# Cross outputs of a decoder layer in three split terms, with the gate products and the last chunk's attention output reordered

### Which function is being tuned?

```
Q, K, V = xh @ Wh, kh @ Wh, vh @ Wh                # 2 heads of 128; k = v = context
scores = einsum('bshe,bthe->bhst', Q, K) / sqrt(hd)
masked = scores * Dn[None]                         # decay masks
A = max(abs(masked.sum(axis=0)), 1.0)              # one matrix for all 16 batch entries
O = einsum('hst,bthe->bshe', A, V).reshape(b, s, dim)
Y = groupnorm(O) * gn_gamma + gn_beta
x = x + (relu(x1n @ wg_w) * Y) @ wo_w
```

### What was edited?

The cross output of a chunk becomes three fp32r terms: `aT` and the values are both held as a high and a low part (`aT` in the buffers of `gram`, the values in `v_split` and in buffers that have become free). ScalarE writes the high part (`whole_hi`, `bank_hi`), VectorE the low (`values_lo`): for the early chunks in passes 2 to 4, for the others in the last stretch. Chunk 0's value products move from the start into pass 0, and five dummy products stand where they were; the context of chunks 0 to 2 is loaded at once, later. The last chunk's attention output is turned, split, multiplied with `wout`, added and given its norm statistics by halves (one batch entry each). Of the gate products (`features(..., wg, ...)`) of chunks 2 to 7, four (4 to 7) now stand behind the first cross outputs, where one (7) did.

```diff
-            sp.dma_start(const_sb[:, 3 * D:4 * D], const_in[:, 3 * D:4 * D]).then_inc(ld_wh, 16)
-            sp.dma_start(v_all[:, 0, :, :], ctx_in[0]).then_inc(ld_ctx0, 16)
+            load_wqkv(2, ld_wv)
             sp.dma_start(tiles(x_all[:, 1, :]), x_dram[:, 1]).then_inc(ld_x1, 16)
...
+            def whole_hi(c, copied):
+                act.wait_ge(va_sb, copied)
+                whole = v_early[c][:, :, :] if c < len(v_early) else v_all[:, c, :, :]
+                act.activation(v_pair(c)[0], whole, ACT.Copy).then_inc(vs_hi, 1)
+
+            def bank_hi(c, bank):
+                act.wait_ge(vx_ps, VALUE_ORDER.index(c) + 1)
+                act.activation(v_pair(c)[0], halves(bank), ACT.Copy).then_inc(vs_hi, 1)
+
             def attention(i):
+                if 2 <= i < 2 + len(v_early):
+                    whole_hi(i - 2, i - 1)
...
+            def values_lo(c, whole):
+                hi, lo = v_pair(c)
+                dve.wait_ge(vs_hi, SPLIT_ORDER.index(c) + 1)
+                dve.tensor_tensor(lo, whole, hi.bitcast(F32), ALU.subtract).then_inc(vs_lo, 1)
...
                 v_out(i + 1, g_bank[1])
+                if 2 <= i < 2 + len(v_early):
+                    values_lo(i - 2, v_early[i - 2][:, :, :])
...
-            dve.tensor_scalar(aT[:, :, :].rearrange("p k n -> p (k n)"), dabs[:, :], 1.0, None,
-                              ALU.max).then_inc(aT_sb, 1)
+            dve.tensor_scalar(flat_aT[0], dabs, 1.0, None, ALU.max).then_inc(aT_hi, 1)
+            dve.wait_ge(aT_hi, 1)
+            dve.scalar_tensor_tensor(out=flat_aT[1], in0=dabs, scalar=1.0, in1=flat_aT[0].bitcast(F32),
+                                     op0=ALU.max, op1=ALU.subtract).then_inc(aT_lo, 1)
...
             def cross_out(c, bank):
-                v = v_early[c][:, :, :] if c < len(v_early) else v_all[:, c]
-                for h in range(KT):
-                    mm = pe.matmul(bank[:, :].rearrange("p (t h e) -> p t h e", t=TPC, h=KT)[:, :, h, :],
-                                   aT[:, h, :], v[:, h, :], start=True, stop=True)
+                v = v_pair(c)
+                split_lo(c)
+                for an, vn in ((0, 0), (0, 1), (1, 0)):
+                    if c == 0 and an == 1:
+                        pe.wait_ge(aT_lo, 1)
+                    for h in range(KT):
+                        mm = pe.matmul(bank[:, :].rearrange("p (t h e) -> p t h e", t=TPC, h=KT)[:, :, h, :],
+                                       aT[an][:, h, :], v[vn][:, h, :], start=(an == vn == h == 0), stop=(an == 1),
+                                       skip_group_check=True)
...
-                if i == 1:
-                    pe.wait_ge(q_sb, 3)
-                    cross_values(2, g_bank[0])
+                if i < 2:
+                    pe.wait_ge(q_sb, i + 2)
+                    if i == 0:
+                        pe.wait_ge(ld_ctx0, 16)
+                    cross_values(2 * i, g_bank[0])
                 turn_probs(i, 2)
...
             turn(g_bank[0], hn, hT_ps)
-            pe.wait_ge(ld_wh, 16)
-            pe.wait_ge(ld_ctx0, 16)
-            cross_values(0, o_bank)
+            stay_awake(FILL, o_bank)
...
+            split_lo(4)
+            attention_half(0, g_bank[0])
             pe.wait_ge(x1n_sb, 14)
             turn(u_bank[2], x1n, x1nT_ps)
-            features(u_bank[3], wg, 0, x1nT_of(3), w_ps)
-            pe.wait_ge(vd_sb, 1)
-            attention_turn(g_bank[0])
-            pe.wait_ge(x1nT_lo, 7)
-            cross_queries(6, u_bank[1])
-            cross_scores(5)
-            pe.wait_ge(vd_sb, 2)
+            cross_values(5, u_bank[3])
+            attention_half(1, u_bank[0])
+            split_lo(7)
             pe.wait_ge(attT_hi, 8)
-            tokens(both(o_bank), attT, wout, D, 0, y_ps, (attT_lo, 8))
-            pe.wait_ge(w_sb, 3)
-            features(u_bank[0], wg, 0, x1nT_of(4), w_ps)
-            cross_values(5, u_bank[2])
-            pe.wait_ge(att_sb, 16)
-            features(g_bank[1], wg, 0, x1nT_of(5), w_ps)
+            tokens([(o_bank, 0)], attT, wout, D, 0, y_ps, (attT_lo, 8), of=(0,))
+            pe.wait_ge(attT_hi, 9)
+            tokens([(o_bank, 0), (g_bank[1], 0)], attT, wout, D, 0, y_ps, (attT_lo, 9), of=(1,))
+            pe.wait_ge(x1nT_hi, 7)
+            cross_queries(6, u_bank[1], (x1nT_lo, 7))
+            features(g_bank[0], wg, 0, x1nT_of(2), w_ps)
+            cross_scores(6)
             pe.wait_ge(x1n_sb, 16)
-            turn(g_bank[0], x1n, x1nT_ps)
-            cross_scores(6)
+            turn(u_bank[2], x1n, x1nT_ps)
+            split_lo(5)
+            cross_values(6, u_bank[3])
             pe.wait_ge(xf_sb, 1)
             last_cross_scores()
-            pe.wait_ge(w_sb, 4)
-            cross_values(6, u_bank[3])
-            pe.wait_ge(w_sb, 5)
-            features(u_bank[0], wg, 0, x1nT_of(6), w_ps)
-            pe.wait_ge(aT_sb, 1)
+            features(u_bank[0], wg, 0, x1nT_of(3), w_ps)
+            pe.wait_ge(aT_hi, 1)
             pe.wait_ge(x1_sb, 8)
             cross_out(0, o_bank)
             cross_out(1, u_bank[1])
-            pe.wait_ge(va_sb, 6)
-            pe.wait_ge(x1nT_lo, 8)
-            features(u_bank[3], wg, 0, x1nT_of(7), w_ps)
+            pe.wait_ge(w_sb, 3)
+            features(g_bank[0], wg, 0, x1nT_of(4), w_ps)
+            split_lo(6)
+            features(u_bank[3], wg, 0, x1nT_of(5), w_ps)
             cross_out(2, c_bank)
             pe.wait_ge(on_sb, 2)
             turn(u_bank[2], on[0], yT_ps)
             cross_out(3, o_bank)
+            pe.wait_ge(w_sb, 4)
+            features(u_bank[0], wg, 0, x1nT_of(6), w_ps)
...
             tokens(both(g_bank[1]), zT[0], wo, D, 0, z_ps, (zTd_lo, 1))
+            pe.wait_ge(w_sb, 6)
+            pe.wait_ge(x1nT_lo, 8)
+            features(u_bank[3], wg, 0, x1nT_of(7), w_ps)
```

More of the change, by code:

```diff
@@ L72, in bass_decoder_layer_kernel @@
         gram = pair("gram", [P, KT, P])
+        aT = gram
         mask_sb = sb("mask_sb", [P, P + WINDOW], BF16)
@@ L107, in bass_decoder_layer_kernel @@
         norm_x2 = norm_set("_x0"), norm_set("_x1")
-        dec = sb("dec", [P, KT * P])
-        dabs = sb("dabs", [P, KT * P])
         exp_warm = sb("exp_warm", [P, 1])
         mask_full = sb("mask_full", [P, 512])
-        aT = sb("aT", [P, KT, P])
+        v_split = [pair(f"v_split{n}", [P, KT, TOK]) for n in range(3)]
         x1nT_last = pair("x1nT_last", [P, KT, TOK])
@@ L136, in bass_decoder_layer_kernel, with v_pair @@
         x1nT_full = qT[:, :, :]
+        def v_pair(c):
+            if c < 3:
+                return v_split[c][0][:, :, :], v_split[c][1][:, :, :]
+            if c < 6:
+                hi, lo = ((0, 1), (2, 3), (4, 5))[c - 3]
+                return third_of(wqkv[hi // 3], hi % 3, KT), third_of(wqkv[lo // 3], lo % 3, KT)
+            return wout if c == 6 else (x2nT_0[0][:, :, :], x2nT_0[1][:, :, :])
         def x1nT_of(c):
@@ L145, in x1nT_of @@
             return parts[0][:, :, :], parts[1][:, :, :]
+        dec, dabs = hn[:, 0, :], hn[:, 1, :]
         ident = first_sb[:, 0:P]
@@ L175, in bass_decoder_layer_kernel @@
         c_bank = pb("c_bank")
-        ld_x0, ld_x1, ld_x2, ld_x, ld_wh, ld_ctx0, ld_ctx1, ld_ctx, ld_first, ld_wk, ld_wq, ld_wv, ld_mask, ld_const, ld_wag, ld_w = map(
-            sem, "ld_x0 ld_x1 ld_x2 ld_x ld_wh ld_ctx0 ld_ctx1 ld_ctx ld_first ld_wk ld_wq ld_wv ld_mask ld_const ld_wag ld_w".split())
+        ld_x0, ld_x1, ld_x2, ld_x, ld_ctx0, ld_ctx, ld_first, ld_wk, ld_wq, ld_wv, ld_mask, ld_const, ld_wag, ld_w = map(
+            sem, "ld_x0 ld_x1 ld_x2 ld_x ld_ctx0 ld_ctx ld_first ld_wk ld_wq ld_wv ld_mask ld_const ld_wag ld_w".split())
         zeros_set, small_set, pool_const, first_keys, parity_set, bv_twice = map(
@@ L189, in bass_decoder_layer_kernel @@
         s_ps, pT_ps, pv_ps = map(sem, "s_ps pT_ps pv_ps".split())
-        k_sb, q_sb, vt_sb, x1_sb, w_sb, qp_sb, va_sb, vd_sb = map(
-            sem, "k_sb q_sb vt_sb x1_sb w_sb qp_sb va_sb vd_sb".split())
+        k_sb, q_sb, vt_sb, x1_sb, w_sb, qp_sb, va_sb = map(
+            sem, "k_sb q_sb vt_sb x1_sb w_sb qp_sb va_sb".split())
         kp_ps, kp_sb, xf_sb = map(sem, "kp_ps kp_sb xf_sb".split())
@@ L203, in bass_decoder_layer_kernel @@
             sem, "ag4 nm4 pe4 ps4 sh4 x2n0_sb x2nd_sb x2na_sb".split())
-        dec_sb, abs_sb, aT_sb = map(sem, "dec_sb abs_sb aT_sb".split())
+        dec_sb, abs_sb, aT_hi, aT_lo = map(sem, "dec_sb abs_sb aT_hi aT_lo".split())
+        vs_hi, vs_lo = map(sem, "vs_hi vs_lo".split())
         o_ps, yT_ps, z_ps, x2nT_ps, up_ps, ex_ps, dn_ps = map(sem, "o_ps yT_ps z_ps x2nT_ps up_ps ex_ps dn_ps".split())
@@ L232, in z_lo @@
                                  ALU.subtract).then_inc(done, 1)
-        VALUE_ORDER = (0, 1, 2, 3, 4, 5, 7, 6)
+        VALUE_ORDER = (0, 1, 2, 3, 4, 7, 5, 6)
+        SPLIT_ORDER = (0, 1, 2, 4, 7, 5, 3, 6)
         O_BANKS = (o_bank, g_bank[1])
         WAKE = 21
+        FILL = 5
         block = ctx.enter_context(nc.Block())
```

(125 more changed lines are left out.)

### Where does the old version spend its time?

How to read it: one execution, slowest core, us unless ns; L and a number is a source line. 1 busy time by engine, 2 the same in 40 slices (tenths; PEclk the granted TensorE clock), 3 DMA queues, 4 the chain that set the end, 5 groups by cost and what they waited for, 6 DMA issues and landing times.

```text
span 206.9 us, 6003 instructions
## 1 busy us (share of the span) xinstructions
PE 199.8 (97%) x2412; PEld 188.3 (91%) x2412; DVE 160.2 (77%) x408; ACT 134.6 (65%) x268; POOL 84.9 (41%) x173
## 2 busy tenths in 40 slices
PE   7999999999999999999999999999899999999993
PEld 5698899999999999999998999997789999999993
DVE  1669689769779797898795886435899999998684
ACT  3656857948848948769578573354898877565520
POOL 3387855073082082274010010104689375664400
PEclk9999999999999999999999999999999999999999
DMA  6996691121121122211211200000000011030113
GB/s 180 362 373 141 227 297 40 23 59 32 24 52 29 36 48 51 47 28 41 57 30 21 59 3 0 3 0 0 0 5 0 0 54 51 0 100 7 52 54 101
DMA packets 14524, 13.89 MB, mean 67 GB/s; under 512 B 1952, under 2 KB 13088, under 8 KB 14368
## 3 DMA queue, kind: packets, MB, share of 16 engines
q1 hardware_dynamic: 14208, 13.39, 22.6%
q10 hardware_dynamic: 288, 0.12, 0.3%
HBM read 7.34 MB, written 2.10 MB: 46 GB/s over the span
## 4 chain that ended last, share of the span: by engine, by line
PE 77%; DVE 8%; ACT 6%; DMA 2%; POOL 1%; issue 1%; SPq 1%; DVEq 1%; POOLq 0%
PE g_bank L1226 15%; PE g_bank L1211 12%; PE u_bank L1211 8%; PE u_bank L1260 6%; PE u_bank L1197 4%; PE c_bank L1226 4%; PE c_bank L1308 4%; PE u_bank L1251 4%; PE o_bank L1275 4%; PE g_bank L1275 4%; DMA x_all<-in_x_dram 2%; PE g_bank L1295 2%; PE u_bank L1226 2%; ACT w_raw L600 2%; PE o_bank L1285 1%; PE g_bank L1327 1%
## 5 line engine op out<-in xcount | busy, mean ns | idle before, releaser
L311 POOL TENSOR_TENSOR ve<-mv,ln_eps 128x2 f32<-128x2 f32 x16 | 3.1, 195 | 79.9 <-DVE mv L803 79.9
L501 ACT ACTIVATE probs<-probs 128x512 f32<-128x512 f32 x32 | 20.2, 631 | 17.3 <-DVE probs L828 16.9
L828 DVE TENSOR_TENSOR probs<-u_bank,rowmax 128x512 f32<-128x512 f32 x32 | 22.1, 692 | 1.1
L826 DVE TENSOR_REDUCE rowmax<-u_bank 128x8 f32<-128x512 f32 x32 | 21.7, 677 | 0.9 <-PE u_bank L1251 0.9
L509 ACT ACTIVATE probsT<-u_bank 128x512 f32<-128x512 f32 x32 | 18.5, 596 | 5.3 <-PE u_bank L1260 5.3
L1260 PE MATMUL u_bank<-first_sb,probs 128*128 128x128 f32 x128 | 18.6, 275 | 0.4 <-ACT probs L501 0.4
L800 DVE BATCH_NORM_STATS2 bn<-x_all 128x6 f32<-128x256 f32 x32 | 12.0, 417 | 5.7 <-DMA x_all<-in_x_dram 5.4
L1260 PEld LDWEIGHTS u_bank<-first_sb,probs 128*128 128x128 f32 x128 | 14.4, 141 | 1.3 <-ACT probs L501 0.9
L505 ACT ACTIVATE u_bank<-mask_full 128x512 f32<-128x512 f32 x28 | 15.2, 616 | 0.0
L1211 PE MATMUL g_bank<-hT_hi,wqkv_hi 128*128 128x256 f32 x64 | 11.6, 303 | 0.1
L313 POOL TENSOR_TENSOR rs<-ve,minus_half 128x2 f32<-128x2 f32 x16 | 11.1, 696 | 1.3
(11 more groups left out here) (298 smaller groups left out, 613.6 us busy)
## 6 DMA issues: line engine op xcount, KB each, us to landing
v_pairs<-v_tok SPq DMA_DIRECT2D x32, 68.0 KB, 2.3
k_two<-kT SPq DMA_DIRECT2D x56, 32.0 KB, 2.0
out_dram<-x_all SPq DMA_DIRECT2D x7, 256.0 KB, 2.2
x_all<-in_x_dram SPq DMA_DIRECT2D x1, 1280.0 KB, 10.8
v_all<-in_ctx_dram SPq DMA_DIRECT2D x1, 1280.0 KB, 7.0
w_raw<-in_weights_dram SPq DMA_DIRECT2D x1, 1032.0 KB, 5.9
x_all<-in_x_dram SPq DMA_DIRECT2D x3, 256.0 KB, 5.2
wqkv_raw<-in_w_qkv_dram SPq DMA_DIRECT2D x3, 256.0 KB, 4.0
```

Source lines behind the costliest of these rows:

```text
L501: act.activation(p[:, :, :, :], p[:, :, :, :], ACT.Exp, scale=ATT_SCALE).then_inc(exp_sb, 1)
L826: dve.tensor_reduce(rowmax[:, j, :], bank, AX_X, ALU.max).then_inc(max_sb, 1)
L828: dve.tensor_tensor(probs[j][:, :, :, :].rearrange("p u h k -> p (u h) k"), bank, rowmax[:, j, :].unsqueeze(2).broadcast_to([P, TPC * KT * ...
```

### What were the times without the change?

| | |
|---|---|
| profiled execution | 208.82 us, its span 206.9 us |
| TensorE busy | 199.8 us (97%) |
| VectorE busy | 160.2 us (77%) |
| ScalarE busy | 134.6 us (65%) |
| GpSimd busy | 84.9 us (41%) |
| granted TensorE clock | 1.00 of full in every stretch looked at |
| chain that ended last | TensorE 77%, VectorE 8%, ScalarE 6%, DMA 2% |

### Faster or slower?

Run time went down by 0.87%.

The changed kernel took 0.9913 of the time before (95% interval 0.9902 to 0.9924): 206.62 us in the median against 208.6 us on the same chip, and by the ratio 1.8 us less. The ratio leaves out one of the changed kernel's six executions, a slow one of 210.13 us at a mean granted clock of 0.992. The profiled execution has a span of 204.6 us, where the one before had 206.9 us.

A forecast was written before the change was run, and what follows sets the result against it. The prediction took TensorE, busy 97% of the span, to set the time. Its terms, -1.3 (three-term cross outputs), -0.6 (waits filled) and +0.5 us (chunk 0's values), summed to -1.4 us: 207.3 us, range 205.6 to 209.0.

The forecast's parts named there:

- the condition that the forecast set: Around the first cross outputs: they begin earlier by as much as was moved behind them, if the last chunk's halves keep up.
- The cross outputs in three terms: Cross outputs on TensorE: 0.72 us in six split products against 0.88 us in plain fp32; eight chunks save 1.3 us.
- Filling the waits: TensorE's 0.48 and 0.79 us waits for normalised cross outputs: later chunks' gate products fill up to 1.3 us, 0.6 taken.
- the failure of this chain: Last chunk's chain gets no shorter, TensorE idles for three gate groups: 4.3 us lost against 2.8 saved, about 210.2 us.
- Chunk 0's values in pass 0: Value products (0.97 us) move from a gap at the start into pass 0, whose waits swallow part: 0.5 us added.
- The copies and subtractions in passes 2 to 4: Extra work in passes 2 to 4 on engines that wait for TensorE: charged nothing.

### Why was the forecast right, and where its terms were not?

The forecast was 207.3 us, 1.4 us faster; measured was a ratio of 0.9913, 1.8 us faster. The direction was right, and so was the condition that the forecast set. That the sum came so close is in part luck: the largest term came out at half its size, the second at more than twice, the third at nearly nothing, and they were taken to add where they depend on each other.

**The main cause is the order around the decay matrix, made possible by the halves.** The gate products of chunks 4 to 6 (1.43 us each on TensorE) no longer stand ahead of the decay matrix but behind the first cross outputs. With these three groups alone put back, the time from the last chunk's first scores to the third `wo` product was 42.77 us, against 39.78 us in the changed kernel and 41.95 us before. So the place of these groups is worth 3.0 us in the new kernel, more than the whole gain of 41.95 - 39.78 = 2.17 us, and without it the kernel is 0.82 us slower there than before. (It is not quite the old order: chunk 7's gate product, which stood in front of the first wait before, stays behind it.) The reason is a wait. From the first cross output to the turn (transpose) of the first normalised output there pass at least 4.5 us: 4.60 us with three groups back ahead, 4.50 us with one. Apart from the cross output itself, 0.71 us, this is statistics, norm and scaling on VectorE, GpSimd and ScalarE; TensorE can only fill it. With the groups ahead TensorE stood idle for 3.24 us between the first cross output and the third `wo` product, in the changed kernel for 0.25 us (both by its busy time).

**The cross outputs in three terms were forecast at 1.3 us.** The forecast set 0.72 us for six split products against 0.88 us for a plain pair and counted the difference eight times. The difference was right: with plain products put back (on the high parts alone) a cross output held TensorE 0.15 us longer, some 1.2 us over eight chunks. What failed is the step from TensorE's time to the end. Only 0.60 us arrived in the new order (0.7 us by the timed ratios, 0.9945 to 0.9913), that of the first four chunks. From the turn of the second normalised output on, the kernel with plain products and the one with three terms took the same, 10.30 and 10.29 us, because the work of ScalarE and VectorE, which make the inputs of the `wo` products, took as long there as TensorE's. In the old order 0.18 us arrived, about that of the first chunk, since TensorE waits for the norm anyway. The Trainium skill ("FP8 and Floating Point Precision", section "TensorE Precision Notes") says that true fp32 takes four passes through the array. If each split term is one such pass, three terms take three quarters; as an estimate, eight chunks at 0.88 us would save 1.8 us. The trace has no count of passes, and TensorE's time fell by less than that, 1.2 us.

**Filling the waits was forecast at 0.6 us.** TensorE's idle time behind the first cross output fell by 1.47 - 0.25 = 1.22 us, nearly all that there was; the forecast had named this as the most and taken half without a reason for the half. It named the condition, that the last chunk's chain by halves keeps up, and this was the right one. With the product with `wout` waiting for both halves, TensorE waited 0.56 us there and 0.85 us for the last chunk's norm, the first cross output came 1.49 us later by the stretches, and the kernel was back at the time of the one before (ratio 1.0003). The forecast priced the failure of this chain at 4.3 us lost, three gate groups; what the halves guard is 1.5 us, because other products still cover most of the chain. Even by halves it does not keep up wholly: the chain that ended last runs through that norm in the changed kernel, and TensorE is idle for 0.25 us between the last chunk's first scores and the first cross output.

**Chunk 0's values in pass 0 were charged 0.5 us.** Pass 0 did grow by 0.48 us (13.26 to 13.74). What was left out is the start, which got shorter: by 0.57 us between the two kernels, by 0.27 us with this part alone put back. The trace shows where: VectorE's statistics of chunk 1's x, which wait for its load, began at 8.40 us before and at 7.46 us after, and the low part of chunk 0's input, for which TensorE waited at 10.11 us before, stands behind them. Net it is between 0.1 us gained and 0.2 us lost, and the timed ratios with and without it (0.9913, 0.9903) don't differ beyond their intervals.

**The copies and subtractions in passes 2 to 4 were charged nothing**, rightly: passes 1 to 6 took 86.40 us before and 86.35 us after, though VectorE's busy time in them rose from 71.19 to 72.99 us and ScalarE's from 62.88 to 64.45 us.

So the terms, forecast as -1.3, -0.6 and +0.5 us, came out at about -0.6 us for the three terms in the new order, -0.1 us for the start between the two traces, and the rest, some -1.6 us, for the order with the halves. (The two profiled executions differ by 2.3 us, a little more than the 1.8 us of the timed ratio.) This split holds for the changed kernel with one piece put back at a time; in another sequence the shares would be others.

Two things stay open. Ahead of the decay matrix the new sequence with all gate groups back takes 26.02 us where the old one took 25.44 us for the same groups of products. Idle time of TensorE is 0.24 us of these 0.6 us, and the old sequence had none; which of the new small steps costs the rest isn't known. And the timed ratio of the kernel with three groups put back (1.0126) is larger than its stretches explain. Its four executions had a mean granted clock of 0.989 to 0.992, in the profiled one from pass 1 (0.91 there), long before the edit acts; why is open.

### What carries over to other kernels?

Where many independent products share an engine with one long dependent chain, ask of each product on which side of the chain's start it stands: work ahead of it delays the chain by its full length, work behind it is free as long as a wait is left to fill. A cheaper instruction in front of a wait that another engine sets is worth almost nothing until the wait is filled, so the two have to be made together, and their savings can't be added. Price the filling wait by wait: one group moved cost 0.83 us because it emptied the first wait, although the sums over the whole stretch left room for it. And a saving on the busiest engine counts only up to the point where the work of other engines takes as long: here the savings of four chunks of eight arrived.

### What was not expected of the hardware?

A pair of split products is recorded as 0.40 us long, while pairs in a row start 0.24 us apart, so TensorE's busy time counts part of each short wait as work: between the kernels with plain products and with three terms it differed by 0.82 us, where the starts of the same pieces of work differ by 0.15 us a chunk, 1.2 us in all. Starts mislead too at a change of kind: six split products took 0.79 us behind a turn and 0.71 us behind their own kind, but the turn in front was as much shorter (0.35 us, against 0.44 us in front of another turn). So the cost of a product is safer read from spans that end inside work which both kernels have.
